# A four-layer tower in slots: sine part last, an outer product between two transposes, epsilon in another form

## The chip, the cores and the metric

The kernel runs on all 8 cores of one Trainium2 chip. Each core computes 4 of the 32 sequences and no core talks to another. The metric is the time in device microseconds of the slowest core; lower is better. TensorE, VectorE (DVE), ScalarE (ACT), GpSimd (POOL) and SyncE (SP) each run their own instructions in program order and wait for each other through semaphores.

## What is computed

For 32 sequences of 128 rows the reference builds a state-space kernel of length 1024, and adds to it, in turn, a small tower and a mixture of low-rank experts, each over a normalised copy. All is float32. The change lies in the tower:

```python
h = layernorm(h) @ Win.T + bin                       # (32, 128, 128)
for p in range(4):                                   # four layers
    y = silu(layernorm(h, l1w, l1b))
    y = sconv(y, phazor, last_conv)                  # decaying complex convolution along the rows
    h = h + y * scl
    y = layernorm(h, l2w, l2b)
    y = silu(y @ w1.T + b1) @ w2.T + b2              # 128 -> 512 -> 128
    h = h + y
out = layernorm(h, lnlw, lnlb) @ Wout.T + bout
```

The convolution of `sconv` is a first-order recurrence with a complex factor. The kernel turns it into two real scans along the free dimension: multiply by cosine and sine tables, scan each with the modulus, multiply by scaled cosine and sine tables again, and add.

## The kernel before

**Stages of the kernel.** From 0 to about 105 us the state-space kernel is built in 16 batches, then a projection gives `res`, the tower's input, one 128x128 tile per sequence. The tower runs from about 110 to 184 us. Then the experts follow, one sequence after the other.

**The tower is a pipeline of slots.** There are 16 pairs k of layer and sequence (4 layers, 4 sequences on a core), and `slots(run)` calls `run(t, stage)` for t = 0 to 18 with `stage[q] = t - q`. Each slot so works on four pairs: stage 0 normalises a pair ahead of its convolution, stage 1 convolves, stage 2 normalises ahead of the two linear layers, stage 3 runs these. Each engine has its own `slot` function, and the order of calls in it is the engine's queue. `LAST_PAIR0` is 16. Slots 3 to 15 have all four stages. From slot 16 on stages fall away.

**TensorE** (L1151 to L1204) does in a slot: `hidden` of stage 3 (4 products, each of two passes, L1165), `unhidden` of stage 3 (the bias as an outer product with a row of ones, L1170, then 4 products of `hid` with `w2`, L1173, two passes each), the cosine part of stage 1 (`scan_c` against the identity, L1195), the transpose of stage 2 (L1155), the sine part of stage 1 (`scan_s` against the identity, L1200), which signals `t_conv`, and the transpose of stage 0. All of stage 1 and 3 add into one PSUM bank per sequence, the stream. The first four pairs also add `res` into the stream (L1193).

**VectorE** (L880 to L935): statistics of the streams of stages 0 and 2 (L866; that of stage 2 waits for `t_conv`), their aggregates (L871), `uc`, the product of `act_s` with the cosine table (L894), variance plus epsilon `ve` (L899), the scans `scan_c` and `scan_s` (L905, L909), the products of these with the scaled tables (L913 cosine, L917 sine), and then `normalise` (L877) for stage 2 and for stage 0. The normalisation reads the stream in PSUM, except that stage 0 of the first four pairs reads `res` in SBUF.

**ScalarE**: `hid`, the SiLU of the hidden products (L602), a piece of a weight rounded for later (L591), `zb`, the scaled transpose of stage 2 (L610), and `act_s`, the SiLU of the transpose of stage 0 (L618).

**GpSimd** (L459 to L480): `us`, the product of `act_s` with the sine table (L467), `rs`, the reciprocal root of `ve` by a power (L471), and then one or more pieces of work for the experts, the rest of a weight after its rounding: `wol` and `lbl` (L443) in slots 0 to 2, 17 and 18, and one piece of `wbl` (L453) in each of slots 2 to 17.

Of the kernel before, what the change touches and what calls it, by code (L numbers as in the profile page):

```python
# [12 lines left out]
ALU = mybir.AluOpType  # L13
# [7 lines left out]
D = 128  # L21
NL = 4
FC = 4
# [15 lines left out]
EPS = 1e-5  # L39
# [11 lines left out]
NB = H // BLOCK  # L51
# [5 lines left out]
STREAM = (2, 3, 6, 7)  # L57
# [70 lines left out]
def build_program(nc, x1, x2, params, vecs_in, bin_in, win_t, w1_t, w2_t, b2_in, wout_t, wcat_t, bbase_in,  # L128
                  lora_b, out):
    with ExitStack() as ctx:  # L130
        def sem(name):
            return ctx.enter_context(nc.semaphore(name))

        def held(stack, name, shape, dt=F32):
            return stack.enter_context(nc.sbuf_tensor(name, shape, dt))
# [3 lines left out]
        res = held(ctx, "res", [P, C, D])  # L139
# [11 lines left out]
        b2 = held(ctx, "b2", [1, NL, D])  # L151
# [4 lines left out]
        ident = held(ctx, "ident", [P, P])  # L156
        over_l = held(ctx, "over_l", [P, P])
        ones = held(ctx, "ones", [1, P])
# [3 lines left out]
        sin_s = held(ctx, "sin_s", [P, NL, H])  # L162
# [7 lines left out]
        psum = ctx.enter_context(nc.psum_tensor("psum", [P, 8, 512], F32))  # L170
# [34 lines left out]
        mv = held(ctx, "mv", [P, 2, 2, 2])  # L205
        ve = held(ctx, "ve", [P, 2, 2])
# [5 lines left out]
        scan_c = held(ctx, "scan_c", [P, 2, H])  # L212
        scan_s = held(ctx, "scan_s", [P, 2, H])
# [40 lines left out]
        s_wmean, s_wneg, s_wcen, s_winc, s_kb, s_sq, s_proj, s_fold, s_stat, s_cm, s_m2, s_kve, s_krs, s_res = (  # L254
            sem("p_" + n) for n in ("wmean", "wneg", "wcen", "winc", "kb", "sq", "proj", "fold", "stat", "cm", "m2", "ve", "rs", "res"))

        s_tab, s_tanh = sem("t_tab"), sem("t_tanh")

        (t_bn, t_mv, t_xn, t_tp, t_s) = ([sem(f"t_{n}{w}") for w in "12"] for n in ("bn", "mv", "xn", "tp", "s"))
        t_ve, t_rs = sem("t_ve"), sem("t_rs")  # L260
# [21 lines left out]
        seqs = [(k % C, k // C, k % 2) for k in range(NL * C)]  # L282
# [373 lines left out]
        def _(dve):  # L656
            v = nc.vector
            tt, ts, stt = v.tensor_tensor, v.tensor_scalar, v.scalar_tensor_tensor
# [214 lines left out]
            def normalise(t, k, w):  # L873
                c, lay, u = seqs[k]
                dve.wait_ge(t_rs, t + 1)
                wait(dve, t_tp[w], k - 1)
                ts(xn[:, w, u], stream(k, w), mv[:, u, w, 0:1], rs[:, u, w:w + 1], ALU.subtract,  # L877
                   ALU.mult).then_inc(t_xn[w], 1)

            def slot(t, stage):  # L880
                norms = [(stage[q], q // 2) for q in (0, 2) if stage[q] is not None]
                k = stage[1]
                for n in norms:

                    if n[1] or t == 0 or t >= C:
                        statistics(*n)
                for n in norms:
                    aggregate(*n)
                if k is not None:
                    c, lay, u = seqs[k]  # L890
                    if k == 0:
                        dve.wait_ge(s_tab, 2)
                    dve.wait_ge(t_s[0], k + 1)
                    tt(uc[:, u], act_s[:, u], cos_t[:, lay], ALU.mult).then_inc(t_uc, 1)  # L894
                w = normed(stage)
                if w is not None:
                    for k_, w_ in norms:
                        dve.wait_ge(t_mv[w_], k_ + 1)
                    ts(ve[:, t % 2, w], mv[:, t % 2, w, 1], EPS, None, ALU.add).then_inc(t_ve, 1)  # L899
                if k is not None:  # L900
                    modulus = cols[:, 6, lay:lay + 1].broadcast_to([P, H])
                    dve.wait_ge(t_uc, k + 1)

                    wait(dve, t_conv, k - 1)
                    v.tensor_tensor_scan(scan_c[:, u], modulus, uc[:, u], cols[:, 12, lay:lay + 1], ALU.mult,  # L905
                                         ALU.add).then_inc(t_sc, 1)
                if k is not None:
                    dve.wait_ge(t_us, k + 1)
                    v.tensor_tensor_scan(scan_s[:, u], modulus, us[:, u], cols[:, 13, lay:lay + 1], ALU.mult,  # L909
                                         ALU.add).then_inc(t_ss, 1)  # L910
                if k is not None:
                    dve.wait_ge(t_sc, k + 1)
                    tt(scan_c[:, u], scan_c[:, u], cos_s[:, lay], ALU.mult).then_inc(t_mc, 1)  # L913
                    if k == 0:
                        dve.wait_ge(s_tab, 3)
                    dve.wait_ge(t_ss, k + 1)
                    tt(scan_s[:, u], scan_s[:, u], sin_s[:, lay], ALU.mult).then_inc(t_ms, 1)  # L917
                if t == 0:
                    block_residual(2, range(2, C))
                if t == LAST_PAIR0 + 1:  # L920
                    front_norm(0)
                for n in reversed(norms):
                    normalise(t, *n)
                if t == LAST_PAIR0 + 2:
                    front_zl(0)
                    front_x0(0, 0)
                    front_xl(0, 0)
                    front_x0(0, 1)
                    front_x0(1, 1)
                if t + 1 < C:  # L930

                    block_residual(NB - 1, [t + 1])
                    statistics(t + 1, 0)
                if t == LAST_PAIR0:
                    front_statistics(0)  # L935
# [140 lines left out]
        def _(pe):  # L1076
            mm = nc.tensor.matmul
            pe.wait_ge(s_win, 16)
            pe.wait_ge(s_const, 1)
            for k in range(A):  # L1080
                ins = mm(psum[:, 6, 0:D], over_l[:], winm[:, k, 0:D], start=(k == 0), stop=(k == A - 1))
# [10 lines left out]
            for k in range(A):  # L1092
# [4 lines left out]
                ins = column_means([k], 1, LATE_COLUMNS)  # L1097
# [5 lines left out]
            for k in range(A):  # L1103
                o = psum[:, 2 + k // 4, k % 4 * D:(k % 4 + 1) * D]
                mm(o, ident[:], winm[:, k, 0:D], start=True, stop=False)
                ins = mm(o, ident[:], wmean[:], start=False, stop=True)
# [44 lines left out]
            def turned(k, w):  # L1151
                c, lay, u = seqs[k]
                pe.wait_ge(t_xn[w], k + 1)
                wait(pe, t_s[w], k)
                nc.tensor.transpose(psum[:, w, 0:H], xn[:, w, u], ident[:]).then_inc(t_tp[w], 1)  # L1155

            def hidden(k):
                c, lay, u = seqs[k]
                pe.wait_ge(t_s[1], k + 1)
                for f in range(FC):  # L1160
                    bank, at = hidden_at(f)
                    if f % 2 == 0:

                        wait(pe, t_hid, FC * (k - 1) + f + 2 if k else 0)
                    mm(psum[:, bank, at:at + H], w1[:, lay, f * P:(f + 1) * P], zb[:, u], start=True,  # L1165
                       stop=True).then_inc(t_w1, 1)

            def unhidden(k):
                c, lay, u = seqs[k]
                mm(psum[:, STREAM[c], 0:D], ones[:], b2[:, lay], start=False, stop=False, skip_group_check=True)  # L1170
                for f in range(FC):
                    pe.wait_ge(t_hid, FC * k + f + 1)
                    ins = mm(psum[:, STREAM[c], 0:D], hid[:, u, f], w2[:, lay, f], start=False, stop=(f == FC - 1),  # L1173
                             skip_group_check=True)
                ins.then_inc(t_w2, 1)

            def slot(t, stage):
                k = stage[3]
                if k is not None:
                    hidden(k)  # L1180
                    if t == LAST_PAIR0 + 2:
                        front_wout(0)

                        pe.wait_ge(t_hid, FC * NL * C)
                        front_wout(1)
                    unhidden(k)
                k = stage[1]
                if k is not None:
                    c, lay, u = seqs[k]
                    if lay == 0:  # L1190

                        pe.wait_ge(s_res, NB + (c + 1 if c else 0))
                        mm(psum[:, STREAM[c], 0:D], ident[:], res[:, c], start=True, stop=False, skip_group_check=True)  # L1193
                    pe.wait_ge(t_mc, k + 1)
                    mm(psum[:, STREAM[c], 0:D], scan_c[:, u], ident[:], start=False, stop=False, skip_group_check=True)  # L1195
                if stage[2] is not None:
                    turned(stage[2], 1)
                if k is not None:
                    pe.wait_ge(t_ms, k + 1)
                    mm(psum[:, STREAM[c], 0:D], scan_s[:, u], ident[:], start=False, stop=True, skip_group_check=True).then_inc(t_conv, 1)  # L1200
                if stage[0] is not None:
                    turned(stage[0], 0)
                if t == LAST_PAIR0 + 1:
                    front_turned(0)  # L1204

# [44 lines left out]
            for c in range(C):  # L1250
                u = c % 2
# [13 lines left out]
                for k in range(A):  # L1265
                    ins = nc.tensor.transpose(psum[:, 2 + k // 4, (k % 4) * P:(k % 4 + 1) * P], kt[:, k, c, :], ident[:])  # L1266
# [98 lines left out]
```

## Time and profile before

| | us |
|---|---|
| median of 3 runs | 256.2 (256.08 to 273.8) |
| the profiled execution | 256.73 |
| its span on the slowest core, core 6 | 254.9 |
| spans of all cores | 250.1 to 254.9 |
| TensorE busy, of the span | 203.9 (80%) |
| VectorE busy | 210.4 (83%) |
| ScalarE busy | 119.3 (47%) |
| GpSimd busy | 126.1 (49%) |

Busy times are shares of the whole span; the tower is only about 75 us of it. The granted clock of TensorE, as a share of full speed, was 0.935 on average on core 6. A row of the timeline gives the start of an instruction (or of a merged run of equal ones), its length from start to end, its engine, source line, operation, the tile that it writes and those that it reads. Instructions of one engine overlap a little, so the distance from one start to the next says more of the pace than the length does. The ends of matmuls are modelled.

### The profile page before, as it was taken

The page shows a single profiled execution, that of the slowest core. Times are in us where ns is not written, and L with a number is a line of the kernel's source. Part 1 is how long each engine was busy: PE and PEld are TensorE (multiplying, and loading weights), DVE is VectorE, ACT ScalarE, POOL GpSimd, SP SyncE. Part 2 cuts the span into 40 slices and gives each one's busy share as a digit, 9 for nine tenths or more (in the row PEclk, how much of TensorE's full clock was granted, in tenths as well). Part 3 has the DMA queues.
Part 4 walks back from the last instruction along what each step waited for, and adds up shares of the span by engine and source line. Part 5 has one row for each costly group of instructions (what it writes and reads, how often), then busy time and mean ns, then how long its engine had stood idle before and what let it go on. Part 6 is the DMA issues. An engine that isn't in the chain of part 4 may idle for free.

```text
span 254.9 us, 4367 instructions; the slowest of 8 cores (250.1 to 254.9 us)
## 1 busy us (share of the span) xinstructions
PE 203.9 (80%) x1526; PEld 177.5 (70%) x1526; DVE 210.4 (83%) x522; ACT 119.3 (47%) x283; POOL 126.1 (49%) x191
## 2 busy tenths in 40 slices
PE   0579927556898988315999999998899999999991
PEld 0534517556898988303888887887789989999891
DVE  5999999999999994679778998888397976696762
ACT  2489992144538483613467776675425031300100
POOL 7899999996000001057658888887414040040400
PEclk9999997976999999955589999999999999999998
DMA  4999950000000000000000000000000030201102
GB/s 94 312 317 306 315 213 3 0 0 3 0 3 3 0 3 1 0 0 0 3 0 4 1 0 3 0 3 0 4 0 3 0 82 3 82 1 54 31 0 82
DMA packets 5720, 12.28 MB, mean 48 GB/s; under 512 B 577, under 2 KB 3521, under 8 KB 5186
## 3 DMA queue, kind: packets, MB, share of 16 engines
q1 hardware_dynamic: 5698, 12.00, 15.2%
q8 instruction: 12, 0.20, 0.3%
q14 instruction: 10, 0.08, 0.1%
HBM read 9.90 MB, written 2.10 MB: 47 GB/s over the span
## 4 chain that ended last, share of the span: by engine, by line
PE 47%; DVE 40%; issue 5%; ACT 5%; DMA 1%; POOL 0%; DVEq 0%
DVE fine_d L297 8%; DVE much_d L294 8%; PE psum L1165 7%; PE psum L1173 7%; PE psum L1235 6%; PE psum L1237 6%; PE psum L1236 6%; PE psum L1170 3%; ACT zb L610 2%; DVE ex L684 2%; DVE res L821 2%; DVE tab_d L770 2%; DVE far_d L770 2%; PE psum L1195 2%; PE psum L1266 1%
## 5 line engine op out<-in xcount | busy, mean ns | idle before, releaser
L1119 PE MATMUL psum<-much_d,fine_d 128*64 128x64 f32 x256 | 33.0, 232 | 12.5 <-DVE much_d L800 12.5
L1119 PEld LDWEIGHTS psum<-much_d,fine_d 128*64 128x64 f32 x256 | 26.6, 145 | 14.1 <-DVE much_d L800 13.7
L1235 PE MATMUL psum<-wbh,xh 128*128 128x324 f32 (+1 forms) x96 | 33.4, 348 | 0.0
L568 ACT ACTIVATE kt<-psum 64x256 f32<-64x256 f32 x32 | 19.3, 603 | 29.0 <-PE psum L1120 28.8
L1120 PE MATMUL psum<-much_d,fine_d 128*64 128x64 f32 x256 | 32.6, 231 | 0.0
L1237 PE MATMUL psum<-wbh,xl 128*128 128x324 f32 (+1 forms) x96 | 32.5, 338 | 0.0
L1236 PE MATMUL psum<-wbl,xh 128*128 128x324 f32 (+1 forms) x96 | 32.5, 338 | 0.0
L1120 PEld LDWEIGHTS psum<-much_d,fine_d 128*64 128x64 f32 x256 | 26.8, 146 | 0.0
L453 POOL TENSOR_TENSOR wbl<-wraw,wbh 128x580 fp32r<-128x580 f32 x16 | 24.8, 1552 | 0.0
L427 POOL TENSOR_TENSOR rsk<-rsk,powers 128x3 f32<-128x3 f32 (+1 forms) x2 | 1.4, 716 | 46.7 <-DVE rsk L814 46.7
L297 DVE TENSOR_TENSOR fine_d<-tab_d 128x512 f32<-128x512 f32 x32 | 23.5, 776 | 0.0
L1165 PE MATMUL psum<-zb,w 128*128 128x128 f32 x128 | 20.2, 305 | 3.2 <-ACT zb L610 3.2
L602 ACT ACTIVATE hid<-psum,vecs 128x128 f32<-128x128 f32 x64 | 18.5, 367 | 8.7 <-PE psum L1165 8.6
L294 DVE TENSOR_TENSOR much_d<-xw,far_d 128x512 f32<-128x512 f32 x32 | 22.1, 731 | 0.1
L1165 PEld LDWEIGHTS psum<-zb,w 128*128 128x128 f32 x128 | 17.0, 207 | 7.1 <-ACT zb L610 7.1
L489 POOL TENSOR_TENSOR rso<-rso,powers 128x1 f32<-128x1 f32 x4 | 2.2, 553 | 39.7 <-DVE rso L1012 39.7
L1087 PE MATMUL psum<-wraw,over_l 128*128 128x512 f32 (+1 forms) x48 | 18.8, 559 | 2.1 <-DMA wraw<-wcat_t 2.1
L1173 PE MATMUL psum<-w,hid 128*128 128x128 f32 x128 | 19.5, 297 | 0.0
L1237 PEld LDWEIGHTS psum<-wbh,xl 128*128 128x128 f32 x96 | 18.0, 188 | 1.4
L1235 PEld LDWEIGHTS psum<-wbh,xh 128*128 128x128 f32 x96 | 18.1, 189 | 1.3
L1236 PEld LDWEIGHTS psum<-wbl,xh 128*128 128x128 f32 x96 | 18.1, 188 | 1.3
L1173 PEld LDWEIGHTS psum<-w,hid 128*128 128x128 f32 x128 | 16.3, 199 | 2.0 <-ACT hid L602 0.2
(240 smaller groups left out, 541.1 us busy)
## 6 DMA issues: line engine op xcount, KB each, us to landing
wraw<-wcat_t SPq DMA_DIRECT2D x4, 1160.0 KB, 15.0
w<-w_t SPq DMA_DIRECT2D x2, 1024.0 KB
out<-h SPq DMA_DIRECT2D x8, 162.0 KB, 4.4
out<-h SPq DMA_DIRECT2D x4, 188.0 KB, 2.5
winm<-win_t SPq DMA_DIRECT2D x1, 512.0 KB, 6.5
woraw<-wout_t SPq DMA_DIRECT2D x1, 512.0 KB, 13.7
lbraw<-lora_b SPq DMA_DIRECT2D x1, 512.0 KB, 13.5
bbase<-bbase_in SPq DMA_DIRECT2D x1, 512.0 KB, 14.3
```

The costliest lines, as they stand in the source:

```text
L294: yield tt(dst.rearrange("p h (a c) -> p h a c", c=C), xw[:, part, t, :].unsqueeze(2).broadcast_to(wide_x), far[:, part, :, t].rearrange(" ...
L297: yield tt(dst.rearrange("p h (b a) -> p h b a", a=8), near[:, part, 0, t].unsqueeze(2).broadcast_to(wide_p), near[:, 1 - part, 1, t].unsq ...
L453: tt(wbl[:, k, n], wraw[:, k, n], wbh[:, k, n].bitcast(F32), ALU.subtract).then_inc(w_lo, 1)
L568: ins = a(kt[half * FINE:(half + 1) * FINE, :, :, h0:h0 + GH].rearrange("p a c h -> p h a c"), psum[0:FINE, ROTATED[s % 4], :].rearrange(" ...
L1087: ins = mm(psum[:, bank, 0:cols_.stop - cols_.start], over_l[:], wraw[:, k, cols_], start=(k == 0), stop=(k == A - 1))
L1119: mm(o, fine_d[:, s % DB, 0, h], much, start=True, stop=False)
L1120: ins = mm(o, fine_d[:, s % DB, 1, h], much, start=False, stop=True)
L1165: mm(psum[:, bank, at:at + H], w1[:, lay, f * P:(f + 1) * P], zb[:, u], start=True, stop=True).then_inc(t_w1, 1)
L1173: ins = mm(psum[:, STREAM[c], 0:D], hid[:, u, f], w2[:, lay, f], start=False, stop=(f == FC - 1), skip_group_check=True)
L1235: mm(dst, xh[:, u, k, :], wbh[:, k, o:o + n], start=(k == 0), stop=False)
L1236: mm(dst, xh[:, u, k, :], wbl[:, k, o:o + n], start=False, stop=False)
L1237: return mm(dst, xl[:, u, k, :], wbh[:, k, o:o + n], start=False, stop=(bank == 4 and k == A - 1))
```

## The change

Four edits. On VectorE `ve` is made by `scalar_tensor_tensor` as max(var + eps, var) in place of var + eps. On VectorE the sine multiplication L917 is moved from ahead of the two normalisations to behind them. On TensorE the fourth of the four products with `w2` is moved from the end of `unhidden` to between the two transposes. On TensorE the sine part moves from between the transposes to behind both of them. No transfer, tile or weight is added.

```diff
-                    ts(ve[:, t % 2, w], mv[:, t % 2, w, 1], EPS, None, ALU.add).then_inc(t_ve, 1)
+                    stt(ve[:, t % 2, w], mv[:, t % 2, w, 1], EPS, mv[:, t % 2, w, 1], ALU.add, ALU.max).then_inc(t_ve, 1)
...
                     tt(scan_c[:, u], scan_c[:, u], cos_s[:, lay], ALU.mult).then_inc(t_mc, 1)
-                    if k == 0:
-                        dve.wait_ge(s_tab, 3)
-                    dve.wait_ge(t_ss, k + 1)
-                    tt(scan_s[:, u], scan_s[:, u], sin_s[:, lay], ALU.mult).then_inc(t_ms, 1)
                 if t == 0:
                     block_residual(2, range(2, C))
                 if t == LAST_PAIR0 + 1:
                     front_norm(0)
                 for n in reversed(norms):
                     normalise(t, *n)
+                if k is not None:
+                    if k == 0:
+                        dve.wait_ge(s_tab, 3)
+                    dve.wait_ge(t_ss, k + 1)
+                    tt(scan_s[:, u], scan_s[:, u], sin_s[:, lay], ALU.mult).then_inc(t_ms, 1)
...
-            def unhidden(k):
+            def unhidden(k, pieces):
                 c, lay, u = seqs[k]
-                mm(psum[:, STREAM[c], 0:D], ones[:], b2[:, lay], start=False, stop=False, skip_group_check=True)
-                for f in range(FC):
+                if 0 in pieces:
+                    mm(psum[:, STREAM[c], 0:D], ones[:], b2[:, lay], start=False, stop=False, skip_group_check=True)
+                for f in pieces:
                     pe.wait_ge(t_hid, FC * k + f + 1)
                     ins = mm(psum[:, STREAM[c], 0:D], hid[:, u, f], w2[:, lay, f], start=False, stop=(f == FC - 1),
                              skip_group_check=True)
-                ins.then_inc(t_w2, 1)
+                if FC - 1 in pieces:
+                    ins.then_inc(t_w2, 1)
...
+            def convolved_rest(k):
+                c, lay, u = seqs[k]
+                pe.wait_ge(t_ms, k + 1)
+                mm(psum[:, STREAM[c], 0:D], scan_s[:, u], ident[:], start=False, stop=True,
+                   skip_group_check=True).then_inc(t_conv, 1)
...
-                    unhidden(k)
+                    unhidden(last, (0, 1, 2))
                 if k is not None:
...
+                    convolved(k)
                 if stage[2] is not None:
                     turned(stage[2], 1)
-                if k is not None:
-                    pe.wait_ge(t_ms, k + 1)
-                    mm(psum[:, STREAM[c], 0:D], scan_s[:, u], ident[:], start=False, stop=True, skip_group_check=True).then_inc(t_conv, 1)
+                if last is not None:
+                    unhidden(last, (3,))
                 if stage[0] is not None:
                     turned(stage[0], 0)
+                if k is not None:
+                    convolved_rest(k)
```

`convolved(k)` holds the addition of `res` and the cosine part as they stood in `slot` before.

## Rows read from the trace of the kernel before

**Rows 1.** Chain of waits in order of time, middle of the tower: start us, us, what.

```profile
142.75 0.47 ACT zb L610
143.26 1.16 PE psum L1165 x8
...
144.83 1.09 PE psum L1173 x8
145.92 0.22 PE psum L1195 x2
146.29 0.47 ACT zb L610
```

**Rows 2.** Timeline, slot 8: start us, us, engine line op, shapes, [idle before <-releaser].

```profile
142.55 0.39 PE L1200 MATMUL psum<-ident,scan_s 128*128 128x128 f32 x2
...
142.97 0.30 DVE L866 BATCH_NORM_STATS2 st<-psum 128x6 f32<-128x128 f32 x1 [0.26 <-PE psum L1200]
...
143.59 0.29 DVE L894 TENSOR_TENSOR uc<-act_s,cos_t 128x128 f32<-128x128 f32 x1
143.63 0.56 POOL L467 TENSOR_TENSOR us<-act_s,sin_t 128x128 f32<-128x128 f32 x1 [0.52 <-ACT act_s L618]
143.80 0.42 DVE L899 TENSOR_SCALAR ve<-mv 128x2 f32<-128x2 f32 x1
...
144.13 0.47 DVE L905 TENSOR_TENSOR_SCAN scan_c<-cols,uc 128x128 f32<-128x128 f32 x1
...
145.07 1.58 POOL L453 TENSOR_TENSOR wbl<-wraw,wbh 128x580 fp32r<-128x580 f32 x1
...
145.09 0.28 DVE L917 TENSOR_TENSOR scan_s<-scan_s,sin_s 128x128 f32<-128x128 f32 x1
145.29 0.72 DVE L877 TENSOR_SCALAR xn<-psum,mv,rs 128x128 f32<-128x128 f32 x2
```

**Rows 3.** Timeline, slot 16 and the start of slot 17.

```profile
172.13 0.15 DVE L899 TENSOR_SCALAR ve<-mv 128x1 f32<-128x1 f32 x1
172.25 0.56 DVE L905 TENSOR_TENSOR_SCAN scan_c<-cols,uc 128x128 f32<-128x128 f32 x1
...
173.13 1.52 POOL L453 TENSOR_TENSOR wbl<-wraw,wbh 128x580 fp32r<-128x580 f32 x1
173.29 1.50 DVE L917 TENSOR_TENSOR scan_s<-scan_s,sin_s 128x128 f32<-128x128 f32 x1
...
174.72 0.40 DVE L877 TENSOR_SCALAR xn<-psum,mv,rs 128x128 f32<-128x128 f32 x1
...
175.17 0.33 PE L1155 MATMUL psum<-ident,xn 128*128 128x128 f32 x1 [0.70 <-DVE xn L877]
...
176.05 1.16 PE L1165 MATMUL psum<-zb,w 128*128 128x128 f32 x8 [0.33 <-ACT zb L610]
```

**Rows 4.** Line L917 on core 0: duration ns min/median/max, first and last start.

```profile
L917 DVE TENSOR_TENSOR scan_s<-scan_s,sin_s x16: 274/280/1502, 115.6 to 170.5; 128x128 f32<-128x128 f32 x16
```

**Rows 5.** Timeline, slot 2 and the start of slot 3.

```profile
118.05 0.30 DVE L866 BATCH_NORM_STATS2 st<-psum 128x6 f32<-128x128 f32 x1
...
118.48 0.53 DVE L894 TENSOR_TENSOR uc<-act_s,cos_t 128x128 f32<-128x128 f32 x1
...
120.02 0.86 POOL L443 TENSOR_TENSOR wol<-woraw,woh 128x256 fp32r<-128x256 f32 x1
...
120.84 1.40 POOL L453 TENSOR_TENSOR wbl<-wraw,wbh 128x580 fp32r<-128x580 f32 x1
...
121.71 2.07 PE L1165 MATMUL psum<-zb,w 128*128 128x128 f32 x8
```

**Rows 6.** Three stretches: us, busy PE, PEld, DVE, ACT, POOL, PEclk, DMA, GB/s.

```profile
65.00:70.00 5.00, 3.94 (x53) 3.74 (x52) 4.93 (x9) 3.33 (x7) 0.00 (x0) 1.00 0.00 0
122.00:124.00 2.00, 2.00 (x9) 1.78 (x9) 1.90 (x9) 1.10 (x4) 1.77 (x4) 0.50 0.00 0
132.00:168.00 36.00, 33.67 (x244) 28.64 (x243) 32.08 (x122) 25.56 (x72) 29.10 (x30) 1.00 0.01 2
```

More of the change, by code:

```diff
@@ L1174, in unhidden, with convolved @@
                              skip_group_check=True)
-                ins.then_inc(t_w2, 1)
+                if FC - 1 in pieces:
+                    ins.then_inc(t_w2, 1)
+            def convolved(k):
+                c, lay, u = seqs[k]
+                if lay == 0:
+                    pe.wait_ge(s_res, NB + (c + 1 if c else 0))
+                    mm(psum[:, STREAM[c], 0:D], ident[:], res[:, c], start=True, stop=False, skip_group_check=True)
+                pe.wait_ge(t_mc, k + 1)
+                mm(psum[:, STREAM[c], 0:D], scan_c[:, u], ident[:], start=False, stop=False, skip_group_check=True)
+            def convolved_rest(k):
+                c, lay, u = seqs[k]
+                pe.wait_ge(t_ms, k + 1)
+                mm(psum[:, STREAM[c], 0:D], scan_s[:, u], ident[:], start=False, stop=True,
+                   skip_group_check=True).then_inc(t_conv, 1)
             def slot(t, stage):
-                k = stage[3]
-                if k is not None:
-                    hidden(k)
+                last, k = stage[3], stage[1]
+                if last is not None:
+                    hidden(last)
                     if t == LAST_PAIR0 + 2:
@@ L1185, in slot @@
                         front_wout(1)
-                    unhidden(k)
-                k = stage[1]
+                    unhidden(last, (0, 1, 2))
                 if k is not None:
[L1189 to L1195, printed above, removed]
+                    convolved(k)
                 if stage[2] is not None:
                     turned(stage[2], 1)
-                if k is not None:
-                    pe.wait_ge(t_ms, k + 1)
-                    mm(psum[:, STREAM[c], 0:D], scan_s[:, u], ident[:], start=False, stop=True, skip_group_check=True).then_inc(t_conv, 1)
+                if last is not None:
+                    unhidden(last, (3,))
                 if stage[0] is not None:
                     turned(stage[0], 0)
+                if k is not None:
+                    convolved_rest(k)
                 if t == LAST_PAIR0 + 1:
```

## The prediction

> **What bounds the kernel now.** I read four views: the chain of waits over the tower, then one middle slot of the tower in the timeline of all engines, then the last slot that still has a convolution, then the way into the tower. In the chain the reader should see one pattern that repeats every 3.54 us (zb at 142.75 and again at 146.29): ScalarE's zb, TensorE's eight hidden passes, the bias, eight outer-product passes, the two passes of the cosine part, a transpose, and zb again [rows 1]. TensorE's own order sets that pace. In the middle slot the reader should see how little room the other two engines have: VectorE waits only 0.26 us, for the sine part's product, and GpSimd starts its wbl piece of 1.58 us with no idle time ahead of it [rows 2].
>
> What matters most here is a line that the chain of the middle slots never shows. In slot 16, the last with a convolution, the sine multiplication (L917) takes 1.50 us. No idle time stands before it and it follows its scans on the same engine; but it began at 173.29, GpSimd's wbl had begun at 173.13 and ended at 174.65, and L917 ended at 174.79, 0.14 later [rows 3]. In the middle slots the same pair of instructions begins 0.02 us apart and L917 takes 0.28 [rows 2]. So L917, which reads two SBUF tiles, stands still when it comes well after wbl has begun, and is free when it comes with it. Core 0 shows the same: 1.502 us once among sixteen, with a median of 0.280 [rows 4]. The normalisations, which read PSUM here, run in 0.36 each (0.72 for two) beside a running wbl [rows 2]: the order of before puts L917 at wbl's start and only readers of PSUM beside the rest of it.
>
> **The change part by part.** I call the start of scan_c in a slot s.
>
> *Fourth outer product.* TensorE does the same passes, but two of the eight outer-product passes move from ahead of the stage-2 transpose to behind it. They lie then under zb (0.47) [rows 1]. The eight take 1.09, so the path from hidden passes to zb loses 0.27; the other bound is two passes at the pace of the cosine part, 0.22 [rows 1]. I take 0.22. It is worth that per slot only while TensorE sets the pace. Its cover is zb; without that cover the same 0.22 comes back.
>
> *Epsilon.* The same one instruction per slot, now with a second SBUF tile as input. Today its 128x2 form takes 0.42 where GpSimd's us runs beside it (143.80 to 144.22, us until 144.19) [rows 2], and its 128x1 form 0.15 [rows 3]. These two are the bounds for the new form. I take 0.15, because (below) us ends before it begins, and then neither form has anything to wait for. The Trainium skill (SBUF — State Buffer, "SBUF: two separate sides") says that a VectorE instruction in a two-port mode or with two SBUF inputs shares one pair of ports with GpSimd, held for the whole instruction by whichever came first. By that rule the new form beside a running us would be held just as the old one, 0.42, and the edit would bring nothing; L917's 1.50 agrees with the rule.
>
> *Sine part last.* L917 moves behind both normalisations, so behind rs, and therefore behind the start of wbl, which is GpSimd's next instruction after rs. From scan_c to the start of wbl it is 0.94 (144.13 to 145.07) [rows 2]; I take 0.95, as nothing ahead of it changes but the epsilon. The first normalisation starts 1.16 after scan_c today, less the 0.20 that L917 stood ahead of it (145.09 to 145.29): s+0.96. The two take 0.72, so L917 is issued at s+1.68 and would end at s+1.96. wbl takes 1.52 in the slot where L917 waited for it [rows 3], so it ends at s+2.47, and L917 0.14 later, at s+2.61. The hold is 0.65 a slot.
>
> Queued behind it: on VectorE the next slot's statistics; on TensorE the sine product and behind that, in program order, the eight hidden passes of the next slot. The loop that now closes is: statistics to uc 0.43 (118.05 to 118.48, act_s being there already) [rows 5]; uc to epsilon 0.21 [rows 2]; epsilon to scan_c 0.12 [rows 3]; scan_c to wbl 0.95; wbl 1.52; the rest of L917 0.14; VectorE's end to TensorE's start 0.05 (175.12 to 175.17) [rows 3]; start of the sine product to the next statistics 0.42 [rows 2]. Sum 3.84 against 3.54: +0.30 a slot.
>
> The other loops are shorter, so they add nothing. TensorE's is 3.54 - 0.22 = 3.32; it idles some 0.5 a slot ahead of the sine product. On GpSimd, us comes 3.91 after the hidden passes today (143.26 to 143.63 plus one period) [rows 2], 3.69 without the moved passes. The hidden passes start at 0.27 behind L917 (0.05 and the sine product's 0.22), that is at s-0.96 in terms of the next slot; us then runs from s+2.73 to s+3.29, after wbl and before uc at s+3.5 and the epsilon at s+3.7. That is why the epsilon finds no us beside it.
>
> *The way in.* In slot 2 the stage-0 normalisation reads SBUF (res), and GpSimd has two pieces, wol (120.02 to 120.88) and wbl (120.84, 1.40 long) [rows 5]. The normalisation would wait for the first, and L917 follow at about 120.8. If wbl gets in before it, L917 ends at 122.38, the sine product starts at 122.43, its two passes take twice 0.22 at the granted clock of 0.50 [rows 6], and the first hidden passes start at 122.87 instead of 121.71: +1.16. If L917 gets in first, the slot gains some 0.2 by the earlier normalisation. I take +0.9: no gap stands between GpSimd's pieces, and the slots that follow are TensorE's own and hand on what they get, less about 0.2 by the moved passes.
>
> *The way out.* Slot 16 has no stage-0 sequence, and L917 stood ahead of its normalisation already and paid the 1.50. From scan_c to the next hidden passes is 3.80 today (172.25 to 176.05) [rows 3]. With the order changed, L917 ends at the same s+2.54, but transpose and zb no longer wait for it: sine product at s+2.59, hidden passes at s+2.81. That gives back 0.99, of which VectorE's later work (the final statistics still come behind L917) keeps about 0.1: -0.9.
>
> Sum: +0.9 on the way in, 11 x 0.30 = +3.3 from the scan of slot 5 to that of slot 16, -0.9 on the way out, and +0.1 where the moved passes stand ahead of the last transposes in slot 17: +3.4. The profiled execution took 256.73 us for its span of 254.9, so 260.1 against it; the runs shown have a median of 256.2, so the forecast for a median is **259.6**, 1.3% slower. All that follows the tower only starts later.
>
> **The rivals.**
> *Faster: L917 is not held in its new place.* The place is the stretch between wbl's start and L917's issue, 0.73 later. For it: in the middle slots L917 and wbl do overlap [rows 2]. Against it: slot 16, here and on core 0. Then VectorE's loop is 0.43 + 0.21 + 0.12 + 0.96 + 0.72 + 0.28 + 0.05 + 0.42 = 3.19, and TensorE's 3.32 binds: 11 x -0.22 = -2.4; slot 16 also gets back the 1.22 that L917 was held: -3.6, or 252.6. It decides from the point where the loop comes under 3.54, that is if L917 ends 0.30 before s+2.61.
>
> *The hold falls on slack.* If the statistics and the hidden passes had 0.3 us in hand, the period would stay near 3.54, and way in and way out (0.9 and -0.9) leave 256.2: no change. For it: VectorE did wait 0.26 a slot [rows 2]. Against it: that wait was for the very product that now comes later.
>
> *The clock falls as well.* TensorE's busy share of the tower would fall from 33.67/36 to 86% (times 3.54/3.84). At 79% (3.94 of 5.00) it kept 1.00; at the way in it stood at 0.50, the lower of its levels (1.2 against 2.4 GHz) [rows 6]. Two slots there would cost 3.6: eight hidden passes took 2.07 at that clock against 1.16 [rows 1, 5], so a slot's 3.2 us of passes grow by some 2.5, less the 0.5 to 0.7 of idle time. That is 263.2.
>
> **How the numbers follow.** Forecast 0.75 (its own range 258.0 to 261.4: 0.1 on the period is 1.1, and the way in lies between -0.2 and +1.16), not held 0.10, slack 0.07, clock 0.08. Some 2% (5.1 us) is what a measurement of this kernel can tell from no change. Slower by more than that (above 261.3) is the clock case and the upper end of the forecast, 0.08 + 0.12 = 0.20; faster by over 2% (below 251.1) needs more than the first rival gives, 0.03; within, 0.77. The range 256.0 to 262.6 takes in forecast, slack and part of the clock case, and leaves the not-held case out.
>
> **What would show it.** In the profile of after: L917 at 0.9 us or so in nearly every slot from the second on, each time ending 0.14 after a wbl; TensorE idle ahead of the sine product, released by L917; one zb 3.84 after the other; L899 near 0.15; the chain running through wbl and L917 in place of TensorE's passes; in slot 16 the normalisation ahead of L917. If L917 stays at 0.28 with a pace of 3.3, the hold was wrong and so is the sign. A period between 3.54 and 3.84 means that GpSimd's piece ended earlier than I put it, a clock under 1.00 in the tower the third rival.

## The result, and the profile after

The changed kernel takes 259.23 us (median of 4 runs, 258.66 to 259.85) against 256.14 for the kernel before: the ratio is 1.0135 with a 95% interval of 1.0106 to 1.0164. It is slower by 1.3%, with the forecast at 259.6. A few executions, the 273.8 us on record for the kernel before among them and two of the four of the second experiment below (273.2 and 273.7), are 3% to 7% longer, with a granted clock of 0.78 to 0.87 on two or four of their cores wherever it is on record; they count in the medians and ranges and in no ratio. The profiled execution shown below has a span of 257.5 us on core 7, its slowest.

The first view is the sine multiplication by its line, L924 in the changed kernel. It took 0.28 in nearly every slot before; its columns are those of [rows 4].

```profile
L924 DVE TENSOR_TENSOR scan_s<-scan_s,sin_s x16: 278/854/1509, 116.5 to 177.0; 128x128 f32<-128x128 f32 x16
```

The median is now 0.854 us. The next view is the timeline of the middle of the tower, slots 8 and 9 of the changed kernel; it answers to [rows 2].

```profile
145.16 0.48 DVE L905 TENSOR_TENSOR_SCAN scan_c<-cols,uc 128x128 f32<-128x128 f32 x1
...
145.29 0.84 POOL L471 TENSOR_TENSOR rs<-ve,powers 128x2 f32<-128x2 f32 x1 [0.76 <-DVE ve L899]
145.56 0.46 DVE L909 TENSOR_TENSOR_SCAN scan_s<-cols,us 128x128 f32<-128x128 f32 x1
...
146.11 1.42 POOL L453 TENSOR_TENSOR wbl<-wraw,wbh 128x580 fp32r<-128x580 f32 x1
146.17 0.73 DVE L877 TENSOR_SCALAR xn<-psum,mv,rs 128x128 f32<-128x128 f32 x2
...
146.81 0.86 DVE L924 TENSOR_TENSOR scan_s<-scan_s,sin_s 128x128 f32<-128x128 f32 x1
...
147.72 0.49 PE L1192 MATMUL psum<-ident,scan_s 128*128 128x128 f32 x2 [0.43 <-DVE scan_s L924]
...
148.25 0.30 DVE L866 BATCH_NORM_STATS2 st<-psum 128x6 f32<-128x128 f32 x1 [0.37 <-PE psum L1192]
...
148.87 0.16 DVE L899 SCALAR_TENSOR_TENSOR ve<-mv 128x2 f32<-128x2 f32 x1
148.97 0.48 DVE L905 TENSOR_TENSOR_SCAN scan_c<-cols,uc 128x128 f32<-128x128 f32 x1
```

wbl begins at 146.11 and ends at 147.53. L924 is issued at 146.81, behind both normalisations, and ends at 147.67: 0.14 after wbl, the distance that [rows 3] had shown. TensorE waits 0.43 for it, begins the sine product at 147.72, and VectorE's statistics follow at 148.25 after 0.37 of waiting. From scan_c to scan_c (145.16 to 148.97) it is 3.81 us, against 3.54 before.

The third view is slot 16 and the start of slot 17, as in [rows 3].

```profile
175.68 0.48 DVE L905 TENSOR_TENSOR_SCAN scan_c<-cols,uc 128x128 f32<-128x128 f32 x1
...
176.64 0.41 DVE L877 TENSOR_SCALAR xn<-psum,mv,rs 128x128 f32<-128x128 f32 x1
...
176.97 1.19 DVE L924 TENSOR_TENSOR scan_s<-scan_s,sin_s 128x128 f32<-128x128 f32 x1
...
178.21 0.49 PE L1192 MATMUL psum<-ident,scan_s 128*128 128x128 f32 x2 [0.55 <-DVE scan_s L924]
...
178.53 1.06 PE L1166 MATMUL psum<-zb,w 128*128 128x128 f32 x8
```

Here the normalisation is now ahead of the multiplication. From scan_c to the hidden passes of slot 17 it is 2.85 (175.68 to 178.53), against 3.80.

The fourth view is slot 2, as in [rows 5].

```profile
120.56 1.40 POOL L453 TENSOR_TENSOR wbl<-wraw,wbh 128x580 fp32r<-128x580 f32 x1
...
120.60 1.51 DVE L924 TENSOR_TENSOR scan_s<-scan_s,sin_s 128x128 f32<-128x128 f32 x1
...
122.16 0.80 PE L1192 MATMUL psum<-ident,scan_s 128*128 128x128 f32 x2 [0.93 <-DVE scan_s L924]
...
122.75 1.92 PE L1166 MATMUL psum<-zb,w 128*128 128x128 f32 x8
```

L924 takes 1.51 and ends 0.15 after wbl, and the first hidden passes start at 122.75, 1.04 later than before. It began only 0.04 after wbl here; in the middle slots before it began 0.02 after wbl and was free [rows 2].

Last, two stretches: first of core 7 after the change, then the same half microsecond of core 6 before it. The columns are those of [rows 6].

```profile
129.00:129.50 0.50, 0.50 (x5) 0.50 (x5) 0.36 (x3) 0.17 (x1) 0.25 (x1) 0.58 0.00 0
...
132.00:168.00 36.00, 32.05 (x230) 27.50 (x228) 32.28 (x115) 23.59 (x66) 24.84 (x29) 1.00 0.01 1
```

```profile
129.00:129.50 0.50, 0.50 (x4) 0.50 (x4) 0.50 (x3) 0.11 (x1) 0.39 (x2) 0.50 0.00 0
```

The clock stayed at 1.00 in the tower. On the way in it rose a little earlier after the change: 0.58 of full speed in this half microsecond against 0.50.

Put together from the starts of scan_c: slot 1 to slot 5 takes 18.87 on core 7 and took 18.65 on core 6 before, +0.2. Slot 5 to slot 16 takes 41.97 (133.71 to 175.68) and took 38.74 (133.51 to 172.25), +3.2; each of the eight cores gives 41.97 to 41.99 and 38.72 to 38.74. From scan_c of slot 16 to `zl` of the tower's end it is 7.15 against 8.01, -0.9. The sum is +2.6 on these two cores. On the way in the eight cores differ: two of the cores before needed 16.1 to 16.2 where the others needed 18.2 to 18.8, and all eight after need 18.8 to 19.5. Between medians the times grew by 3.1. On the page the chain that ended last is now 53% VectorE and 33% TensorE, where it was 40% and 47%.

### The profile page after: what moved, and what is told of

Same layout as the page of the kernel before. It is cut to its first block, busy times and chain, and to the rows that moved or that the text cites. A ratio compares the mean times of both kernels' runs of the same rounds, so it can differ in the third digit from the quotient of the medians.

```text
span 257.5 us, 4367 instructions; the slowest of 8 cores (255.2 to 257.5 us)
## 1 busy us (share of the span) xinstructions
PE 204.9 (80%) x1526; PEld 178.8 (69%) x1526; DVE 213.6 (83%) x522; ACT 119.3 (46%) x283; POOL 123.0 (48%) x191
## 4 chain that ended last, share of the span: by engine, by line
DVE 53%; PE 33%; issue 8%; ACT 3%; DMA 1%; POOL 0%; DVEq 0%
DVE fine_d L297 8%; DVE much_d L294 8%; PE psum L1247 6%; PE psum L1249 6%; PE psum L1248 6%; DVE scan_s L924 5%; PE psum L1192 3%; DVE xn L877 3%; DVE scan_c L905 3%; DVE ex L684 2%; DVE tab_d L770 2%; DVE st L866 2%; DVE res L821 2%; DVE far_d L770 2%; DVE scan_c L913 1%
## 5 line engine op out<-in xcount | busy, mean ns | idle before, releaser
L1120 PE MATMUL psum<-much_d,fine_d 128*64 128x64 f32 x256 | 34.1, 237 | 11.3 <-DVE much_d L800 11.3
L1120 PEld LDWEIGHTS psum<-much_d,fine_d 128*64 128x64 f32 x256 | 27.4, 150 | 13.0 <-DVE much_d L800 12.6
L1121 PE MATMUL psum<-much_d,fine_d 128*64 128x64 f32 x256 | 33.6, 235 | 0.0
L1121 PEld LDWEIGHTS psum<-much_d,fine_d 128*64 128x64 f32 x256 | 27.6, 151 | 0.0
L453 POOL TENSOR_TENSOR wbl<-wraw,wbh 128x580 fp32r<-128x580 f32 x16 | 22.7, 1418 | 0.0
L1175 PE MATMUL psum<-w,hid 128*128 128x128 f32 x128 | 21.9, 297 | 0.0
L471 POOL TENSOR_TENSOR rs<-ve,powers 128x2 f32<-128x2 f32 (+1 forms) x18 | 14.3, 795 | 13.2 <-DVE ve L899 13.2
L1175 PEld LDWEIGHTS psum<-w,hid 128*128 128x128 f32 x128 | 18.2, 204 | 2.0 <-ACT hid L602 0.2
L1166 PE MATMUL psum<-zb,w 128*128 128x128 f32 x128 | 18.1, 288 | 0.1
```

The lines of the kernel that those rows point to most:

```text
L453: tt(wbl[:, k, n], wraw[:, k, n], wbh[:, k, n].bitcast(F32), ALU.subtract).then_inc(w_lo, 1)
L1120: mm(o, fine_d[:, s % DB, 0, h], much, start=True, stop=False)
L1121: ins = mm(o, fine_d[:, s % DB, 1, h], much, start=False, stop=True)
```

## The experiments

Two theories stood against each other. H: the sine multiplication is held by GpSimd's running wbl piece, and what waits for it goes round with it. S: the order alone costs the time, since the sine product now comes last in TensorE's queue and the next statistics behind it.

**One part undone: the multiplication ahead of the normalisations again.**

```diff
                     tt(scan_c[:, u], scan_c[:, u], cos_s[:, lay], ALU.mult).then_inc(t_mc, 1)
+                    if k == 0:
+                        dve.wait_ge(s_tab, 3)
+                    dve.wait_ge(t_ss, k + 1)
+                    tt(scan_s[:, u], scan_s[:, u], sin_s[:, lay], ALU.mult).then_inc(t_ms, 1)
...
                     normalise(t, *n)
-                if k is not None:
-                    if k == 0:
-                        dve.wait_ge(s_tab, 3)
-                    dve.wait_ge(t_ss, k + 1)
-                    tt(scan_s[:, u], scan_s[:, u], sin_s[:, lay], ALU.mult).then_inc(t_ms, 1)
```

> The changed kernel with one part undone: the sine multiplication stands ahead of the two normalisations again; epsilon, the fourth outer product and the sine product on TensorE stay as changed. Theory H (the multiplication is held by GpSimd's running wbl piece): it takes 0.28 us again in the middle slots, TensorE sets the pace with its path shortened by 0.22, so a period of 3.3 us against 3.54 before and 3.81 after the change, and about 253.5 us, 1.0% under the kernel before. Rival S (the time goes because the sine product comes last in TensorE's queue, and the next statistics with it): the period stays near 3.8 us and the time near 259.

Measured: 255.73 us, ratio to before 0.9982 (0.9959 to 1.0006). The multiplication takes 0.285 (median) and the period is 3.51 us. S falls: the sine product is still last. But H's 253.5 us is missed as well. The timeline of this kernel's slot 8 shows why:

```profile
145.03 0.28 DVE L917 TENSOR_TENSOR scan_s<-scan_s,sin_s 128x128 f32<-128x128 f32 x1
...
145.23 0.72 DVE L877 TENSOR_SCALAR xn<-psum,mv,rs 128x128 f32<-128x128 f32 x2
...
145.69 0.33 PE L1155 MATMUL psum<-ident,xn 128*128 128x128 f32 x1
```

TensorE has its cosine part done by about 145.55 and then waits for the stage-2 normalisation, which ends at 145.63, because the multiplication stands ahead of it again. In the chain of waits, which is TensorE alone here, this transpose takes 0.30 and the stage-0 transpose 0.11: of the 0.22 by which TensorE comes earlier, nearly all goes into that wait.

**One part alone: the multiplication behind the normalisations.** On VectorE as changed, all else as before.

```diff
-                    if k == 0:
-                        dve.wait_ge(s_tab, 3)
-                    dve.wait_ge(t_ss, k + 1)
-                    tt(scan_s[:, u], scan_s[:, u], sin_s[:, lay], ALU.mult).then_inc(t_ms, 1)
...
                     normalise(t, *n)
+                if k is not None:
+                    if k == 0:
+                        dve.wait_ge(s_tab, 3)
+                    dve.wait_ge(t_ss, k + 1)
+                    tt(scan_s[:, u], scan_s[:, u], sin_s[:, lay], ALU.mult).then_inc(t_ms, 1)
```

> The kernel before with one part done alone: only the sine multiplication moves behind the two normalisations. Theory H: the multiplication takes 0.85 us in the middle slots as after the change. On TensorE the sine product still stands ahead of the stage-0 transpose, so that act_s, us and uc come later as well: a period of 3.9 to 4.1 us and 260.5 to 262 us, slower than the changed kernel. Rival S: nothing changes but a little, 3.54 to 3.6 us a slot and 256 to 257 us.

Measured: 264.4 and 264.9 us in two executions, slower than both kernels, and the period is 4.22. H is right in kind, L924 takes 0.848 (median), but its cost was put too low. The chain of waits shows the round:

```profile
145.55 0.78 DVE scan_s L924
...
146.37 0.49 PE psum L1201 x2
146.86 0.12 PE psum L1156
147.00 0.47 ACT act_s L618
```

The stage-0 transpose stands behind the held sine product, and act_s behind the transpose, so the whole path through act_s, uc, epsilon and the scans hangs on L924. In the changed kernel the sine product stands behind the transposes, and its chain of waits goes from the product to the statistics (L866) and uc, without act_s: 3.82 instead of 4.22. Epsilon is part of the difference: it takes 0.42 beside us here and 0.16 there, where act_s and so us come earlier. How the 0.40 divides between the parts was not tried apart.

**One part alone: the fourth outer product between the transposes** (behind the sine product, ahead of the stage-0 transpose).

```diff
...
-                    unhidden(k)
+                    unhidden(k, (0, 1, 2))
...
+                if stage[3] is not None:
+                    unhidden(stage[3], (3,))
                 if stage[0] is not None:
                     turned(stage[0], 0)
```

> The kernel before with one part done alone: the fourth outer product stands between the sine product and the stage-0 transpose. Both theories: TensorE sets the pace and its path is 0.22 shorter: period 3.32 us, -2.4 us over the eleven middle slots, 253.7 us. If VectorE or GpSimd has less room than the rows say, the period stops between 3.32 and 3.54.

Measured: 256.69 us, ratio 1.001 (0.9985 to 1.0034); the period is 3.57, not 3.32. The chain of waits is now TensorE alone, end to end:

```profile
142.53 1.15 PE psum L1165 x8
143.68 0.41 PE psum L1171 x2
144.09 0.86 PE psum L1174 x6
144.96 0.22 PE psum L1197 x2
...
145.22 0.33 PE psum L1155
...
145.77 0.22 PE psum L1174 x2
145.99 0.11 PE psum L1155
146.10 1.15 PE psum L1165 x8
```

From one run of hidden passes to the next (142.53 to 146.10) no ScalarE stands in the chain any more: zb is covered in full, and TensorE's own work is the round. Of it, 0.33 is the stage-2 transpose, which waited for the normalisation; the stage-0 transpose, which follows with nothing to wait for, takes 0.11 (145.99). The moved passes can't win more than the 0.21 that TensorE idled in the kernel before, ahead of its hidden passes in the timeline of slot 8:

```profile
143.26 1.16 PE L1165 MATMUL psum<-zb,w 128*128 128x128 f32 x8 [0.21 <-ACT zb L610]
```

Here they lose that to the wait for the normalisation.

**One part alone: epsilon in its new form.**

```diff
-                    ts(ve[:, t % 2, w], mv[:, t % 2, w, 1], EPS, None, ALU.add).then_inc(t_ve, 1)
+                    stt(ve[:, t % 2, w], mv[:, t % 2, w, 1], EPS, mv[:, t % 2, w, 1], ALU.add, ALU.max).then_inc(t_ve, 1)
```

> The kernel before with one part done alone: epsilon in its new form, with two SBUF inputs, beside a running us. If the new form is held by us as the old one is: 0.42 us in the middle slots as before; if it is not: 0.15. In both cases TensorE sets the pace, the period stays 3.54 us and the time 256 us.

Measured: 256.35 us, ratio 1.0019 (0.9997 to 1.004), period 3.54. The line's durations, and then the timeline of slot 16:

```profile
L899 DVE SCALAR_TENSOR_TENSOR ve<-mv x18: 146/414/418, 112.1 to 177.0; 128x2 f32<-128x2 f32 x14, 128x1 f32<-128x1 f32 x4
```

```profile
172.42 0.56 POOL L467 TENSOR_TENSOR us<-act_s,sin_t 128x128 f32<-128x128 f32 x1 [0.52 <-ACT act_s L618]
172.59 0.41 DVE L899 SCALAR_TENSOR_TENSOR ve<-mv 128x1 f32<-128x1 f32 x1
```

The median is 0.414 beside us, so the new form is held like the old one. In slot 16 it is worse off: its 128x1 form takes 0.41 beside a running us, where the old 128x1 form took 0.15 [rows 3], with us running then as well. That is what the Trainium skill's rule says (SBUF — State Buffer, "SBUF: two separate sides"): a second SBUF input makes an instruction one that shares GpSimd's ports.

**The cause taken away: wbl later.** Of each piece 16 columns are made in the slot; the rest of all pieces follows behind the tower.

```diff
-                n = slice(half * WH, (half + 1) * WH)
+                n = slice(half * WH, half * WH + 16)
...
             slots(slot)
+            for i in range(2 * A):
+                rest_of_chunk(i)
```

> The changed kernel, but of each wbl piece only 16 of its 580 columns are made in the slot; the other 564 of every piece are made behind the tower, so the experts start some 20 us later and only the tower is to be read. Theory H: with no long GpSimd instruction left beside it the sine multiplication takes 0.28 us though it still stands behind the normalisations; the period falls to about 3.3 us. Rival S: the period stays near 3.8 us, as the order on VectorE and TensorE is the same.

Measured, in the tower: period 3.37 us on all cores. (The one time of 273.3 us holds the late pieces and says nothing else.) The multiplication's line:

```profile
L931 DVE TENSOR_TENSOR scan_s<-scan_s,sin_s x16: 278/281/826, 116.2 to 171.2; 128x128 f32<-128x128 f32 x16
```

It takes 0.281 at the same place in the same order. The chain of waits in the middle of the tower is now TensorE alone, so 3.37 is the round of its own work. The hold is worth 3.82 - 3.37 = 0.45 us a slot, 5 us over the eleven slots from 5 to 16.

**wbl in four instructions of 145 columns.**

```diff
-                n = slice(half * WH, (half + 1) * WH)
...
-                tt(wbl[:, k, n], wraw[:, k, n], wbh[:, k, n].bitcast(F32), ALU.subtract).then_inc(w_lo, 1)
+                for q in range(4):
+                    n = slice(half * WH + q * WH // 4, half * WH + (q + 1) * WH // 4)
+                    ins = tt(wbl[:, k, n], wraw[:, k, n], wbh[:, k, n].bitcast(F32), ALU.subtract)
+                ins.then_inc(w_lo, 1)
```

> The changed kernel with each wbl piece as four instructions of 145 columns, some 0.4 us each, in place of one of 1.42. Theory H: the multiplication is held only to the end of the piece that runs when it comes, at most about 0.4 us instead of 0.57 on average, and the next piece waits; it takes 0.3 to 0.65 us, the period falls to 3.45 to 3.7 us and the time to 255 to 258. If the hold went by the whole work of GpSimd and not by the instruction, the period stays at 3.8 us.

Measured: 253.84 us, ratio 0.9913 (0.988 to 0.9946): 0.9% faster than the kernel before. The period is 3.45. In the timeline:

```profile
144.50 1.91 POOL L454 TENSOR_TENSOR wbl<-wraw,wbh 128x145 fp32r<-128x145 f32 x4
...
145.21 0.39 DVE L926 TENSOR_TENSOR scan_s<-scan_s,sin_s 128x128 f32<-128x128 f32 x1
```

The multiplication takes 0.39 and is through at 145.60, 0.15 after the second of the four pieces ended (145.45) and with two still to come, so the hold goes by the instruction. GpSimd's four pieces take 1.91 together, and us begins only when they end (146.41): GpSimd's own round is near the pace here.

**One part alone: the sine product behind the stage-0 transpose.** On TensorE the two calls change places, all else as before.

```diff
+                if stage[0] is not None:
+                    turned(stage[0], 0)
                 if k is not None:
                     ...
-                if stage[0] is not None:
-                    turned(stage[0], 0)
```

> The kernel before with one part done alone: on TensorE the sine product stands behind the stage-0 transpose. Theory H: the multiplication stays at 0.28 us, TensorE sets the pace, the product is 0.11 us later and hidden by zb's 0.47: period 3.54 us, 256 us. Rival S: the later product sets the next statistics back, a period of 3.65 us or more and 257 to 259 us.

Measured: 255.66 us, ratio 0.9993 (0.9974 to 1.0013), period 3.54. S falls a second time: the later product alone costs nothing.

**wbl in two instructions, 352 and 228 columns.**

```diff
-                n = slice(half * WH, (half + 1) * WH)
...
-                tt(wbl[:, k, n], wraw[:, k, n], wbh[:, k, n].bitcast(F32), ALU.subtract).then_inc(w_lo, 1)
+                for n in (slice(half * WH, half * WH + 352), slice(half * WH + 352, (half + 1) * WH)):
+                    ins = tt(wbl[:, k, n], wraw[:, k, n], wbh[:, k, n].bitcast(F32), ALU.subtract)
+                ins.then_inc(w_lo, 1)
```

> The changed kernel with each wbl piece as two instructions, of 352 and 228 columns, so that the first ends about when the sine multiplication is ready to read (some 0.9 us after the piece's start; the multiplication is issued 0.7 after it). Theory H, by instruction: the multiplication gets in between the two and takes 0.28 to 0.45 us; GpSimd has two instructions fewer than with four pieces, so its own round (3.45 us there) no longer binds; the period comes near the 3.37 us of the run without wbl, 3.37 to 3.42, and the time to 252.5 to 253.5 us. If it was the shorter pieces as such, and not the gap, the period stays at 3.6 or more.

Measured: 253.19 us, ratio 0.9905 (0.9877 to 0.9933), period 3.36, as in the run without wbl. In the timeline:

```profile
144.81 1.61 POOL L453 TENSOR_TENSOR wbl<-wraw,wbh 128x352 fp32r<-128x352 f32 x2
...
145.52 0.38 DVE L925 TENSOR_TENSOR scan_s<-scan_s,sin_s 128x128 f32<-128x128 f32 x1
```

The pieces run from 144.81 to 146.42. The first ends at 145.75 and the multiplication at 145.90, 0.15 later, beside the second. The sine product follows at 145.95.

**The same without the moved outer product.** `unhidden` does all four products ahead of the cosine part again; wbl stays in two.

```diff
-                    unhidden(last, (0, 1, 2))
+                    unhidden(last, (0, 1, 2, 3))
...
-                if last is not None:
-                    unhidden(last, (3,))
```

> The kernel with wbl in two instructions (352 and 228 columns), with the fourth outer product back ahead of the cosine part and the transposes. If TensorE's path is what binds once the hold is small, the period grows by up to 0.22 us over that of the run with two pieces, to about 3.55 us, and the time by 2.0 to 2.4 us. If VectorE and GpSimd bind, it grows by less than 0.1.

Measured: 255.42 us, ratio 0.9986 (0.9969 to 1.0003), period 3.54. zb stands in the chain of waits again:

```profile
147.06 0.47 ACT zb L611
...
147.57 1.16 PE psum L1167 x8
```

So once the hold is gone the moved passes are worth 0.18 a slot and 2.2 us, close to the 0.21 that TensorE idled before. Alone they were worth nothing.

**One memset in place of wbl's subtraction, and then three.** The first kernel, and the second (both set the low parts to zero instead of computing them):

```diff
-                tt(wbl[:, k, n], wraw[:, k, n], wbh[:, k, n].bitcast(F32), ALU.subtract).then_inc(w_lo, 1)
+                g.memset(wbl[:, k, n].bitcast(F32), 0.0).then_inc(w_lo, 1)
```

```diff
-                tt(wbl[:, k, n], wraw[:, k, n], wbh[:, k, n].bitcast(F32), ALU.subtract).then_inc(w_lo, 1)
+                wait(pool, w_lo, i)
+                g.memset(wbl[:, k, n].bitcast(F32), 0.0)
+                g.memset(h1[:, C - 2, 0:WH], 0.0)
+                g.memset(h1[:, C - 1, 0:WH], 0.0).then_inc(w_lo, 1)
```

> The changed kernel with each wbl piece made by a memset to zero of the same 580 columns in place of a subtraction, so that GpSimd writes SBUF as long as it likes but reads nothing; the low-order part of the experts' weights is thereby left out. If the hold is for reading (two SBUF inputs against an instruction that reads SBUF): the multiplication takes 0.28 us even beside the memset, period near 3.37 us. If any GpSimd instruction holds it: it ends 0.14 us behind the memset, and the period goes by the memset's length.

> The changed kernel with each wbl piece replaced by three memsets of 580 columns (one to the piece, two to space that is not yet in use), 0.58 us each, so that GpSimd writes SBUF from wbl's start for some 1.7 us and reads nothing; the low-order part of the experts' weights is thereby left out. If the hold is for reading: the sine multiplication, issued 0.7 us after the start, takes 0.28 us in the middle of the second memset, period near 3.37 us. If any GpSimd instruction holds it: it takes 0.5 to 0.8 us, ending 0.14 us behind one of the memsets, and the period is 3.45 us or more.

The single memset (253.03 us, period 3.37) told nothing: it took 0.58 and had ended at 144.87 when the multiplication began at 145.01. With three, in the timeline:

```profile
142.71 0.58 POOL L455 MEMSET h<- 128x580 f32 x1
...
142.92 0.28 DVE L927 TENSOR_TENSOR scan_s<-scan_s,sin_s 128x128 f32<-128x128 f32 x1
```

The multiplication runs from 142.92 to 143.20 within the second memset (142.71 to 143.29) and takes its usual 0.28; period 3.37, one time of 254.28 us. GpSimd busy and writing doesn't hold it there.

The way into the tower is another matter. In slot 2 of the same run the normalisation ahead of the multiplication reads `res` in SBUF:

```profile
120.46 1.98 DVE L880 TENSOR_SCALAR xn<-res,mv,rs 128x128 f32<-128x128 f32 x1
120.80 1.64 DVE L927 TENSOR_TENSOR scan_s<-scan_s,sin_s 128x128 f32<-128x128 f32 x1
...
121.78 0.58 POOL L456 MEMSET h<- 128x580 f32 x1
```

Both end at 122.44, 0.08 after the last memset; in slot 3 they take 0.77 and 0.51 and both end 0.08 after the second one. So memsets do hold VectorE here. That it is the normalisation that is held, and that the multiplication only stands behind it, fits both slots, as the multiplication never ends later than it; it was not tried apart.

**wbl in two, epsilon in its old form.**

```diff
-                    stt(ve[:, t % 2, w], mv[:, t % 2, w, 1], EPS, mv[:, t % 2, w, 1], ALU.add, ALU.max).then_inc(t_ve, 1)
+                    ts(ve[:, t % 2, w], mv[:, t % 2, w, 1], EPS, None, ALU.add).then_inc(t_ve, 1)
```

> The kernel with wbl in two instructions (352 and 228 columns) and with epsilon in its old form. In the run with two pieces us ends before epsilon begins, so both forms take 0.15 us there: period 3.37 us and the same time, 253.2 us, within 0.3%. If the new form is what frees the start of the scans, the old one takes 0.4 us and the period grows by up to 0.2 us, 2.2 us in all.

Measured: 253.49 us, ratio 0.9891 (0.9865 to 0.9916), period 3.36, no different from the run with the new form. The line's durations:

```profile
L900 DVE TENSOR_SCALAR ve<-mv x18: 139/155/169, 111.0 to 173.7; 128x2 f32<-128x2 f32 x14, 128x1 f32<-128x1 f32 x4
```

A median of 0.155: where us has ended, both forms are free, and the edit brings nothing.

## Why the prediction came out as it did

**The hold (right).** L917 behind both normalisations waits for wbl in the middle slots and ends 0.14 after it; the loop named runs through it, and the period is 3.82 where 3.84 was forecast. Two terms of the sum were off and cancel. wbl took 1.42, not 1.52: in slot 16 the cosine multiplication had begun 0.02 ahead of wbl (173.11 and 173.13), in the middle slots after the change 0.18 ahead (145.93 and 146.11). And from the sine product to the statistics it is 0.53, not 0.42: two passes after a wait take 0.49 on TensorE, two in a run 0.39. Taking wbl out of the way, or cutting it, removes the hold; changing only TensorE's order does not bring it.

**The way in (a term mis-sized).** The hold in slot 2 is as forecast, 1.51 long, with the hidden passes 1.04 later (1.16 forecast). The step that failed is the next one, that the slots behind it hand on what they get less 0.2: of the 1.04 only 0.2 was left at slot 5 on the cores shown, where +0.9 stood in the sum. The hidden passes of slot 4 began 0.77 later (128.89 against 128.12), but they took 1.24 up to the bias (130.13) where they had taken 1.84 (to 129.96):

```profile
128.12 1.91 PE L1165 MATMUL psum<-zb,w 128*128 128x128 f32 x8
129.96 0.48 PE L1170 MATMUL psum<-b,ones 1*128 1x128 f32 x2
```

```profile
128.89 1.31 PE L1166 MATMUL psum<-zb,w 128*128 128x128 f32 x8
130.13 0.48 PE L1172 MATMUL psum<-b,ones 1*128 1x128 f32 x2
```

The first pair is core 6 before, the second core 7 after. The passes lay later against a clock that rose no later (0.58 against 0.50 from 129.0 to 129.5), so fewer of them ran at the lower level. The forecast's +3.4 is so +2.6 on these cores, and 0.7 of the difference is this term. That the medians are 3.1 apart, and the measured 259.23 only 0.4 under the forecast, is in part luck.

**The way out (right).** -0.9 forecast, 2.85 against 3.80 to the hidden passes and 0.86 up to `zl`. The +0.1 for the moved passes in slot 17 isn't there.

**Epsilon (right in its place).** 0.16 was measured where 0.15 was taken, for the reason given: us has ended. The upper bound, 0.42, is what the form takes beside us.

**The fourth outer product (wrong).** The step that the moved passes are worth 0.22 a slot while TensorE sets the pace left two things out. TensorE idled only 0.21 a slot, and beyond that its own passes are the round. And with its path shorter, the transpose meets the normalisation, which L917 delays by its 0.20 as long as it stands ahead. The parts depend on each other: moved passes alone 256.7, with the hold 259.2, without the hold 253.2. This did not touch the forecast, as TensorE does not set the pace in the changed kernel, but it does touch the first rival, whose loop of 3.32 is 3.37 when the hold is really taken away.

**The rivals.** L917 not held: excluded by its 0.854. Slack: excluded, the period rose to 3.82, with TensorE waiting 0.43 and VectorE 0.37 a slot. The clock: 1.00 all through the middle of the tower, with TensorE busy 89% of it (32.05 of 36.00) where 86% was estimated.

## What to carry to other kernels

Where VectorE and GpSimd share a stage, look in the trace for a VectorE instruction with two SBUF inputs that is once long for no semaphore, and see which GpSimd instruction ran then; its place relative to that instruction is worth more than its place in its own queue. If it has to come behind a long GpSimd instruction, cut that one where the other is ready: two pieces of 352 and 228 columns turned a change of +1.3% into one of -1.0%. And price a shorter path by what its engine idles, not by the length of the work that was moved.

## What the runs showed of the hardware

Writing alone did not hold the multiplication, with its two SBUF inputs, in the middle slots: beside a memset of 0.58 us it took 0.28, beside a subtraction of two tiles it stood until 0.14 after its end. In slots 2 and 3, behind a normalisation from SBUF to SBUF, both stood until 0.08 after a memset. Whether GpSimd's reading alone is enough was not tried apart.

GpSimd pays too. In the middle slots before, wbl took 1.58 with L917 beside its start, against 1.42 after the change, and us took 0.56 where uc had begun 0.04 ahead of it [rows 2], against 0.45 in slot 9 of the changed kernel, where it ran beside statistics of PSUM.

Nor does every GpSimd instruction that reads hold it. In the timeline of the changed kernel rs runs from 145.29 to 146.13, a power of 128x2 elements, and scan_s, with two SBUF inputs, runs inside it in its usual 0.46. A scan can be held: in slot 16 before, scan_c began while us ran and took 0.56 [rows 3], against 0.48 here. And the cosine multiplication L913, of the same form as L924, begins at 145.93, inside rs, and takes 0.27, against 0.26 in slot 8 before. The rule of the Trainium skill's page (SBUF — State Buffer, "SBUF: two separate sides") has the ports held for the whole instruction; this measurement decides otherwise for rs, which makes two results a partition in its 0.84 us.
